# A hybrid attention and mixture kernel: half-height transposes, quarter-array state products, and a new order of the attention pass

**Profile.** How to read it: one execution, slowest core, us unless ns; L and a number is a source line. 1 busy time by engine, 2 the same in 40 slices (tenths; PEclk the granted TensorE clock), 3 DMA queues, 4 the chain that set the end, 5 groups by cost and what they waited for, 6 DMA issues and landing times. The chain is left out here.

```text
span 3589.1 us, 112119 instructions
## 1 busy us (share of the span) xinstructions
PE 3325.1 (93%) x46704; PEld 2526.8 (70%) x46704; DVE 2399.5 (67%) x5853; ACT 1915.5 (53%) x3886; POOL 1238.7 (35%) x1044
## 2 busy tenths in 40 slices
PE   4999999999999999799969999999999999976998
PEld 3777777777777777577746777777677776754776
DVE  3666666565665566677657777777777777756775
ACT  2555555555555555466545544555544555524665
POOL 3333333333333333255513322333222333323554
PEclk9999999999999999899979999999999999988999
DMA  2000000000000000133300000000000000002333
GB/s 92 31 27 30 30 25 30 28 30 27 31 25 30 25 25 28 51 113 108 111 24 10 3 17 3 3 17 3 17 3 3 17 3 3 3 2 75 110 113 107
DMA packets 75808, 128.52 MB, mean 36 GB/s; under 512 B 11312, under 2 KB 21040, under 8 KB 74928
## 3 DMA queue, kind: packets, MB, share of 16 engines
q1 hardware_dynamic: 75312, 121.36, 10.4%
HBM read 85.15 MB, written 2.62 MB: 24 GB/s over the span
## 5 line engine op out<-in xcount | busy, mean ns | idle before, releaser
L677 ACT ACTIVATE a_prob<-a_s,a_shift,a_scale 128x128 f32<-128x128 f32 (+3 forms) x512 | 311.6, 613 | 468.7 <-DVE a_shift L763 468.7
L1766 POOL TENSOR_TENSOR ffn_weighed<-ffn_silu,ffn_shares 128x512 f32<-128x512 f32 x256 | 332.6, 1301 | 264.9 <-ACT ffn_silu L1730 242.3
L976 POOL TENSOR_TENSOR t_rstd<-t_var_eps,minus_half 128x4 f32<-128x4 f32 x96 | 97.6, 1017 | 764.4 <-DVE t_var_eps L1339 764.4
L412 POOL TENSOR_TENSOR a_k_sin<-a_k_swap,sin_swap 128x512 f32<-128x512 f32 x64 | 81.2, 1268 | 679.6 <-DMA a_k_swap<-a_k_own 679.6
L1259 ACT COPY t_num<-t_n 128x512 f32<-128x512 f32 x96 | 56.2, 585 | 465.0 <-PE t_n L1055 464.4
L1882 DVE TENSOR_TENSOR ffn_ps_u<-ffn_weighed,ffn_ps_u 128x512 f32<-128x512 f32 x256 | 177.4, 693 | 153.8 <-POOL ffn_weighed L1766 152.6
L1406 DVE TENSOR_TENSOR t_mixed<-t_s,upto 128x512 f32<-128x512 f32 x384 | 238.3, 683 | 16.1 <-PE t_s L1031 14.4
L1730 ACT ACTIVATE ffn_silu<-ffn_ps_g 128x512 f32<-128x512 f32 x272 | 163.1, 600 | 129.4 <-PE ffn_ps_g L1620 112.9
L760 DVE TENSOR_REDUCE a_neg_max<-a_s 128x2 f32<-128x256 f32 (+3 forms) x256 | 208.7, 815 | 32.1 <-PE a_s L577 30.4
L593 PE MATMUL a_t<-ident,a_prob 128*128 128x128 f32 x1280 | 204.1, 282 | 22.7 <-ACT a_prob L677 14.8
L1715 ACT CAST ffn_h_hi<-ffn_ps_u 128x512 fp32r<-128x512 f32 x272 | 159.4, 586 | 121.9 <-DVE ffn_ps_u L1882 117.2
(11 more groups left out here) (231 smaller groups left out, 8857.2 us busy)
## 6 DMA issues: line engine op xcount, KB each, us to landing
ffn_shares<-ffn_spread SPq DMA_DIRECT2D x256, 256.0 KB, 3.2
a_k_swap<-a_k_own SPq DMA_DIRECT2D x128, 128.0 KB, 2.1
a_y_swap<-a_y_own SPq DMA_DIRECT2D x128, 128.0 KB, 2.0
a_staged<-in_pairs SPq DMA_DIRECT2D x8, 384.0 KB, 2.9
t_next<-in_t_w SPq DMA_DIRECT2D x12, 256.0 KB, 3.2
t_next_rows<-in_t_rows SPq DMA_DIRECT2D x6, 448.0 KB, 4.2
x<-in_x SPq DMA_DIRECT2D x8, 256.0 KB, 4.9
out<-x SPq DMA_DIRECT2D x1, 2048.0 KB, 8.7
```

What stands on the lines that cost most here:

```text
L677: nc.scalar.activation(prob[c % 2][h][:, 0:(c + 1) * P], ps[f"s{h}"][:, 0:(c + 1) * P], ACT.Exp, bias=shift[:, k:k + 1], scale=scale[slot. ...
L1766: nc.gpsimd.tensor_tensor(weighed[n % 2][:], silu[n % 2][:], shares[k % RING][:], ALU.mult).then_inc(weighed_done, 1)
```

**Timings so far.**

- median of 3 runs: 3592.13 us (3590.35 to 3594.06)
- profiled execution, its own time: 3590.85 us
- its span in the trace: 3589.1 us
- mean granted clock of TensorE: 0.977 of full speed
- TensorE matmul busy: 3325.1 us, 93%, 46704 instructions
- VectorE busy: 2399.5 us, 67%, 5853
- ScalarE busy: 1915.5 us, 53%, 3886
- GpSimd busy: 1238.7 us, 35%, 1044
- a_t<-ident,a_prob transposes (L593): 1280, 204.1 us busy
- a_z<-a_probT,a_tok products (L606): 2560 records, 197.5 us busy

**Computes.**

```python
def step(SK_state, inp):            # a chunk of 128 tokens
    q, kk, vk = inp
    ok = jnp.einsum('bhni,bhnj->bhnij', kk, vk)
    SK = jnp.cumsum(ok, axis=2) + SK_state[:, :, None]
    norm = jnp.sqrt(jnp.sum(SK * SK, axis=(-2, -1), keepdims=True)) + 1e-08
    y = jnp.einsum('bhni,bhnji->bhnj', q, SK / norm)
    return (SK[:, :, -1], y)
Qr, Kr = _rotary(Qn), _rotary(K)    # Qn: the y of all chunks
attn = softmax(where(tril, Qr @ Kr.T / sqrt(64), -inf))
out = (attn @ V).reshape(B, N, H * HD) @ w_out + b_out
# attention b, per layer: phi(q), phi(k) by exp features, causal linear attention, norm, ffn
scores = where(tril, Qp @ Kp.T, 0.0)
num = scores @ V + Qp @ kv_before
out = num / (scores.sum(-1) + Qp @ ksum_before + 1e-6)
```

**Modification.**

- **Half-height transposes.** In T (attention a), keys and nums (attention b), each 128x128 transpose becomes two, of 64 input rows each, which go to two PSUM banks in turn. The copies behind them write every other 64 columns.
- **State part.** The result of head h for y (n = 0) lies in the other head's partitions, that for z (n = 1) in its own; y has bank a0 for itself and z bank a1. Ys becomes 32 matmuls of 64 columns in place of 16 of 128; the work inside the chunks is cut in two steps, Yi and Yj, of 16 matmuls of 64 columns each in place of 16 of 128. Keys and scores of a take the heads in swapped partitions, and so do the weights of k, on the host.
- **Output.** The reciprocal row sums are no longer spread on GpSimd, transposed on TensorE and multiplied into headsT. ScalarE copies bank z to headsT; the output product runs for each head by itself, K = 64, into banks a2 and z, and VectorE adds each 128x128 piece to x scaled by its reciprocal.
- **Order.** S2 comes ahead of St, T1 behind it; S3 ahead of W0 and T2, inc ahead of W1 and W2; the orders of ScalarE and VectorE are changed to match, and T0 and T1 fill both t banks.

```diff
@@ -212,12 +212,12 @@
...
-    SLOT = ("P0 T3 S0 P1 W3 inv P2 S1 L outs T0 P3 weights T1 St Xn S2 W0 Yi W1 Ys T2 S3 W2 inc").split()
-    LEAD = "X P0 P1 P2 L P3 Xn St Yi Ys inc".split()
-    ACT = "P0 T3 S0 P1 inv P2 S1 T0 P3 T1 S2 Ys T2 S3".split()
-    DVE = "W3 S0 inv S1 L outs P3 weights St S2 Ys S3 inc rot scale".split()
-    FILLS = dict(X="", Xn="", Yi="", P0="a0 a1", P1="a2 a0", P2="a1 a2", L="a0 a1", P3="a0 a1", St="a2",
-                 Ys="a0 a1", inc="a2", inv="t0", outs="a2", T0="t0", weights="", T1="t1", T2="t0 t1", T3="t0 t1",
+    SLOT = ("P0 T3 S0 P1 W3 inv P2 S1 L outs T0 P3 weights S2 Xn St T1 Yi Yj Ys S3 W0 T2 inc W1 W2").split()
+    LEAD = "X P0 P1 P2 L P3 Xn St Yi Yj Ys inc".split()
+    ACT = "P0 T3 S0 P1 P2 inv S1 T0 P3 S2 Ys T1 T2 S3".split()
+    DVE = "S0 W3 S1 L outs S2 St P3 weights Ys S3 inc rot scale".split()
+    FILLS = dict(X="", Xn="", Yi="", Yj="", P0="a0 a1", P1="a2 a0", P2="a1 a2", L="a0 a1", P3="a0 a1", St="a2",
+                 Ys="a0 a1", inc="a2", inv="", outs="a2 z", T0="t0 t1", weights="", T1="t0 t1", T2="t0 t1", T3="t0 t1",
                  **{f"S{c}": "s0 s1" for c in range(TILES)},
...
@@ -283,26 +283,20 @@
...
             ps[f"a{n}"], ps[f"s{n}"] = ps_a[:, n, :], ps_s[:, n, :]
-        yz = ps_a[:].rearrange("p s (c a n) -> p s c a n", c=TILES, a=2)
...
@@ -455,6 +444,20 @@
...
+                    def side(h, n):
+                        return rows(h if n else 1 - h)
+                    def intra(part):
+                        for c in range(TILES):
+                            for half in range(2):
+                                n = half ^ part
+                                for h in range(2):
+                                    t = nc.tensor.matmul(yz[side(h, n), n, c, half, :],
+                                                         tokens[rows(half), c, h * HD:(h + 1) * HD],
+                                                         lin[h][rows(half), c, n, :], start=part == 0 and c == 0, stop=False,
+                                                         skip_group_check=True)
+                        t.then_inc(s["y_intra"], 1)
                     tokens = tok[slot.parity_in]
...
@@ -514,25 +517,26 @@
...
                             ready(f"a{half}", "P3")
+                        intra(0)
+                    elif step == "Yj":
+                        wait(pe, "y_intra", slot, 1)
+                        pe.nop(nofuse=True)
+                        intra(1)
+                    elif step == "Ys":
+                        ready("a2", "St")
+                        wait(pe, "y_intra", slot, 2)
+                        pe.nop(nofuse=True)
                         for c in range(TILES):
                             for half in range(2):
-                                for h in range(2):
-                                    t = nc.tensor.matmul(yz[rows(h), half, c, :, :],
-                                                         tokens[rows(half), c, h * HD:(h + 1) * HD],
-                                                         lin[h][rows(half), c, :, :], start=c == 0, stop=False,
-                                                         skip_group_check=True)
-                        t.then_inc(s["y_intra"], 1)
-                    elif step == "Ys":
-                        ready("a2", "St")
-                        wait(pe, "y_intra", slot, 1)
-                        pe.nop(nofuse=True)
-                        for half in range(2):
-                            for c in range(TILES):
-                                for h in range(2):
-                                    t = nc.tensor.matmul(yz[rows(h), half, c, :, :], state[rows(h), c, half, :],
-                                                         qv[rows(h), c, :, rows(half)], start=False, stop=c == TILES - 1,
-                                                         skip_group_check=True)
-                            t.then_inc(filled[f"a{half}"], 1)
+                                for n in range(2):
+                                    for h in range(2):
+                                        t = nc.tensor.matmul(yz[side(h, n), n, c, half, :], state[rows(h), c, half, :],
+                                                             qv[rows(h), c, n, rows(half)], start=False,
+                                                             stop=c == TILES - 1 and half == 1, skip_group_check=True)
+                                    if c == TILES - 1 and half == 1:
+                                        t.then_inc(filled[f"a{n}"], 1)
                     elif step == "inc":
...
@@ -543,23 +547,17 @@
...
-                    elif step == "inv":
-                        pe.wait_ge(s["wide"], slot.of("out") + 2)
-                        free("t0")
+                    elif step == "outs":
+                        pe.wait_ge(made_out, slot.layer + 2)
+                        banks = ("a2", "z")
+                        for bank in banks:
+                            free(bank)
                         for c in range(TILES):
-                            t = nc.tensor.transpose(ps["t0"][:, c * P:(c + 1) * P],
-                                                    inv_wide[:, 2 * c:2 * c + 2, :].rearrange("p h d -> p (h d)"),
-                                                    mem["ident"][:])
-                        t.then_inc(filled["t0"], 1)
-                    elif step == "outs":
-                        pe.wait_ge(emptied["z"], slot.fill("z", "inv") + 1)
-                        pe.wait_ge(made_out, slot.layer + 2)
-                        free("a2")
-                        for c in range(TILES):
-                            t = nc.tensor.matmul(ps["a2"][:, c * P:(c + 1) * P], headsT[:, c * P:(c + 1) * P],
-                                                 w_o[:], start=True, stop=True)
-                        t.then_inc(filled["a2"], 1)
+                            for h, bank in enumerate(banks):
+                                t = nc.tensor.matmul(ps[bank][:, c * P:(c + 1) * P], headsT[rows(h), c * P:(c + 1) * P],
+                                                     w_o[rows(h), :], start=True, stop=True)
+                                if c == TILES - 1:
+                                    t.then_inc(filled[bank], 1)
                     elif step[0] == "S":
                         c = int(step[1])
...
@@ -570,30 +568,30 @@
...
-                            nc.tensor.matmul(ps[f"s{h}"][:, 0:(c + 1) * P], query[slot.parity][rows(h), own],
-                                             keys[slot.parity][rows(h), 0:(c + 1) * P], start=True, stop=False)
...
                         for half in range(2):
                             for h in range(2):
...
                                                      start=False, stop=half == 1)
                                 if half:
...
-                        n = c + 1
-                        banks = plan.FILLS[step].split()
+                        for bank in ("t0", "t1"):
+                            free(bank)
                         for h in range(2):
-                            bank, at = banks[h % len(banks)], (h * n if len(banks) == 1 else 0)
                             wait_emptied(pe, f"s{h}", slot, f"S{c}") if c < TILES - 1 else wait_free(pe, f"s{h}", slot, "T3")
-                            if at == 0:
-                                free(bank)
-                            for j in range(n):
-                                t = nc.tensor.transpose(ps[bank][:, (at + j) * P:(at + j + 1) * P],
-                                                        prob[c % 2][h][:, j * P:(j + 1) * P], mem["ident"][:])
-                            if len(banks) == 2 or h == 1:
-                                t.then_inc(filled[bank], 1)
+                            for j in range(c + 1):
+                                at = (h * (c + 1) + j) * HD
+                                for half in range(2):
+                                    t = nc.tensor.transpose(ps[f"t{half}"][:, at:at + HD],
+                                                            prob[c % 2][h][rows(half), j * P:(j + 1) * P],
+                                                            mem["ident"][rows(half), rows(half)])
+                                    if h == 1 and j == c:
+                                        t.then_inc(filled[f"t{half}"], 1)
                     elif step[0] == "W":
                         c = int(step[1])
...
@@ -652,20 +650,18 @@
...
-                        full("a1")
-                        nc.scalar.copy(by_half(y_own), yz[:, :, :, 0, :]).then_inc(emptied["a0"], 1)
+                        nc.scalar.copy(y_own[:], ps["a0"]).then_inc(emptied["a0"], 1)
                     elif step == "inv":
-                        full("t0")
...
+                        act.wait_ge(filled["z"], slot.fill("z", "inv") + 1)
...
                     elif step[0] == "T":
                         c = int(step[1])
```

(98 more changed lines are left out.)

16 lines of the change are left out of this document (2 added, 14 removed).

**Forecast.** The prediction took TensorE to bound both attention stages. About -1.05 us a pass times 64 (-67), -12 in the second stage and -10 from the order took 3592.13 to 3503 us; range 3435 to 3580.

**After the run.** Faster: a run takes 2.2% less time than it did.

The changed kernel takes 3511.13 us (median of 4 runs, 3504.93 to 3516.65) against 3591.24 us beside it: a ratio of 0.9776, 95% interval 0.9762 to 0.9791, so 80 us less. The forecast was 3503 us. Ratios use fast runs alone: one of the ten runs of the kernel before with the new output alone took 11086 us, at a granted clock of 0.514, and is not in its ratio.

The account below looks back on a forecast made before the run.

Parts of the forecast that it names:

- TensorE is the bound, price the change in TensorE time.: Both attention stages: TensorE busy 1287.94 of 1320 and 1305.29 of 1400 us, VectorE has room, so only TensorE time is priced.
- State part, forecast -0.6 for Ys and +0.2 for Yi and Yj a pass: Attention a: Ys on four quarters takes 1.3 us, saving 0.6 a pass; Yi and Yj take 1.3 for 1.1, costing 0.2.
- Transposes, forecast 0.03 us each on 20 a pass: Attention a: two half-height transposes side by side take near 0.11 us for 0.145, saving 0.6 us a pass.
- the forecast's 0.145: Time of one full transpose in us, taken as 0.87/6 from the profile rows.
- the terms of a pass: Attention a: Ys -0.6, Yi and Yj +0.2, transposes -0.6, inv -0.5, output product +0.25; stated sum about -1.05 us.
- The strongest way to the other side: Half-height transposes don't overlap and headsT delays the output product by 0.5; time near 3635 us; slower was given 0.12.
- Output, forecast -0.5 for inv and +0.25 for two products: Attention a: four transposes of inv go, saving 0.5 us a pass; eight output rounds of 0.16 cost 0.25 more.
- Attention b, forecast 12 us of a possible 24: Second stage: 16 transposes a pass halved, -0.5 us times 48 is -24, of which waits eat some, leaving -12.
- The new order, forecast to take idle time away: Inc ahead of W1 and W2, S3 ahead of T2: takes some of a pass's 0.5 us idle, -10 us.
- VectorE's 1 us more a pass: Eight scaled adds for one multiply and one add cost VectorE about 1 us a pass, hidden by TensorE's length.

**Why the forecast time was right, and where its reasons were not.**

**The cause of the measured gain.** 80 us went: by the traces 73 in attention a, whose pass fell from 21.77 to 20.64 us, and about 10 in attention b. The main cause is the state part (the state products in four quarters of the array, y and z in a PSUM bank each). Put alone into the kernel before, it takes 41 us off (ratio 0.9887); half-height transposes of the probabilities alone take nothing off (1.0018, interval 1.0004 to 1.0033), nor does the new output (0.9993). The state part works because it shortens TensorE's work and a chain of other engines at once. From Ys, the step with the products of the state, through the copy of y, the product for z, the running sum, the maximum of S3's scores and the exponentials to T3, the last transposes, the pass took 6.98 us and, with that part alone, 5.87. Ys is the first link of the chain and itself shorter (1.90 to 1.09 us). With y and z in banks of their own VectorE starts z 0.13 us after ScalarE starts on y and not 0.68, which is 0.55 more. The running sum gives 0.34 back, as it takes 1.56 us for 1.23. Yi and Yj, the products inside the chunks, give 0.46 back. By TensorE's own steps alone (-0.81 and +0.46 a pass) it would be 22 us of the 41; neither half of the part, the smaller Ys or the separate banks, ran alone. Some 25 us of the 80 (80 less 41 and the 13 that attention b is worth when undone) come only in company: with the chain shorter the half-height transposes count, and undoing them in the changed kernel costs 30 us. How those 25 us split between transposes, output and order wasn't measured; the order by itself, undone, is 6 us, within noise.

**"TensorE is the bound, price the change in TensorE time."** This step failed. A busy share of 98% hid it: TensorE was busy, but between Ys and T3 it had only 0.36 us less to do than a chain through ScalarE and VectorE takes, and stood ahead of T3 for it. With the transposes at half height alone, TensorE had 33 us less to do (1209.30 to 1176.38 us from 60 to 1300) and the kernel was not faster. The waits it stood at were in the profile before, small ones ahead of the transposes and inc.

**State part, forecast -0.6 for Ys and +0.2 for Yi and Yj a pass, 26 us.** The direction was right and the size small: 41 us alone. TensorE itself got -0.81 and +0.46, net close to the forecast, where the wait between Yi and Yj was left out; so was the shorter way to the running sum, and with it most of the difference.

**Transposes, forecast 0.03 us each on 20 a pass, 38 us.** They overlapped better than priced: a pair takes 0.068 us in a run of eight pairs, where a full one takes 0.133 (the forecast's 0.145 was read from lengths, which overlap). In a run of two pairs there was no such gain: 0.27 us for 0.14. The worth was 0 alone, where the time saved between Ys and T3 turned into waits for the running sum (at inc, the step that needs it) and for the probabilities, and 30 us in the changed kernel, where part of it still stands ahead of inc.

The Trainium skill, page "TensorE: Matmul & The Clock Gate", Part 3 (Packing small matmuls), says that matmuls on different row groups of the array run side by side, and so do loads with them; the trace agrees, with that 0.068 us. The Trainium skill, page "TensorEngine Tiling (Array Packing)", warns under PSUM Bottleneck that tiling speeds up TensorE but not the emptying of PSUM. The trace agrees in part: the transposes alone took 33 us of work from TensorE and no time from the kernel, and the chain that they ran into reads PSUM in the copy of y (0.59 us) and the maximum of S3's scores (1.20), but the running sum (1.23) works in SBUF.

**The sum.** That the total came near is luck: the transposes and the output gave less alone than forecast, and the state part more. An error in adding helped, too: the terms of a pass (-0.6, +0.2, -0.6, -0.5, +0.25) add to -1.25 us and not to the -1.05 that was used, so the forecast's own terms give 3490 us and not 3503. The strongest way to the other side, no overlap in the array, didn't happen; the terms given for it (+1.1 and +0.5 a pass of attention a and +0.9 of attention b, with 0.6 and 0.5 gained) add to some 3667 us and not 3635.

**Output, forecast -0.5 for inv and +0.25 for two products, 16 us.** Here the transposes of the reciprocal sums (step inv) go and the output product is cut in two. Alone it gave nothing that can be measured (-2.5 us, interval across zero). inv was 0.41 us, but the projection behind it (P2) then takes 0.20 longer, with waits for ScalarE's copies, and the stretch from the output product to the end of T1 is 0.17 us longer, 0.10 of it in the two products.

**Attention b, forecast 12 us of a possible 24, the rest eaten by waits.** Right: undoing it costs 13 us (0.9811 against 0.9776), and in the traces TensorE's busy time there fell by 20.6 us and its idle time rose by 11.

**The new order, forecast to take idle time away, 10 us.** The time is in keeping, the way isn't. With the order of before in the changed kernel it takes 6 us more, within noise, but TensorE's idle time didn't go: 58.1 of 1250 us with the old order, 65.1 with the new one (32.1 of 1320 in the kernel before). Six of eight passes gain by the new order, 20.2 us for 20.8. The two at a pair's change lose: VectorE's new order puts the making of the next weights (0.48 and 1.77 us) ahead of the product for z, TensorE then stands 2.5 to 3.0 us ahead of inc, and the two passes take 22.2 and 21.8 us for 21.1 and 20.2. Against the other six that is some 3.5 us a pair, 25 us of the time after, which is an estimate, as no run moved the weights back alone. Moving inc behind W1 and W2 didn't help (9 us more, at the edge of noise): W2 then waits for the copies of T2. VectorE's 1 us more a pass (the scaled adds) was taken as hidden; no run has it apart from the rest of the output.

**The clock, not in the forecast.** The granted clock in attention a was 1.00 before, is 0.99 now, and 0.97 in the changed kernel with the old state part, where TensorE stands ahead of inc for 1.4 us at the median: in one pass after 1.42 us of idle time it fell to 0.50 for about 3 us. That kernel is as slow as the one before (0.9997); with inc moved behind W1 and W2 its clock is 1.00 again and it takes 40 us less. By its trace the 23 passes with a fallen clock are 0.9 us longer than the others, so about half of the 40 us is the clock and half the wait. In the changed kernel the clock fell behind six of the seven long waits at a pair's change, and those next passes took 21.7 to 22.9 us; behind the seventh it didn't, and the next pass took 20.1.

**What to carry to other kernels.**

When an engine is busy for 98% of a stage and still stands at short waits, lay out one pass from such a wait back through all engines before pricing an edit: work taken from the busy engine inside a stretch that another chain also fills was worth nothing here until the chain was shortened. Test a compound change both ways, each part alone and each part undone; the transposes here are worth 0 or 30 us and the state part 41, 79 or 30, by what stands beside them. Put work behind the step that produces a long chain's input, and check what the step moved there waits for itself. When steps are put in a new order, look at a pass that does the rare work too (here new weights, once in eight passes), and not only at a typical one.

**What the runs showed of the hardware.**

- The running sum on VectorE takes 1.22 us in the 40 passes of the kernel before in which GpSimd does nothing beside it, and 1.46 at the median in the changed kernel (1.56 with the state part alone), where it runs while GpSimd splits the next x. In the pass at 750 us GpSimd's subtraction, which starts during the sum, takes 2.01 us and not 1.27. The Trainium skill, page "SBUF — State Buffer", section Who interferes with whom, has VectorE and GpSimd share a port pair that one of them holds at a time, and the lengths fit that; no run here took GpSimd's work away. So the sum, which the new state part starts sooner, seems to have met GpSimd's work, and lost 0.24 to 0.34 us of the chain.
- In the output product two matmuls of K = 64 in different row halves, with 128 columns, go together, and such pairs of records stand 0.106 us apart, but the first 0.21 us, behind matmuls of 64x64; one full K = 128 record takes 0.124. The two products of half depth cost 1.09 us for all four tiles, 0.10 more than the one of full depth.
- TensorE's clock and a single idle time don't go together simply. With the old state part in the changed kernel, an idle time of 1.42 us ahead of a light step (32 records of 2 columns in 0.36 us) was followed by a granted clock of 0.50; the clock was at that level for part of 23 of 61 passes. In the changed kernel a wait of 2.49 us ahead of the same step, in a stretch of 3 us with TensorE busy for 0.51, was not: the clock stayed at 1.00 (rows below). In the kernel before, whose longest wait ahead of that step was 1.2 us from 200 to 1250 us, it stayed at 1.00 there.

```profile
709.00:712.00 3.00, 0.51 (x38) 0.38 (x34) 2.97 (x3) 0.86 (x2) 1.38 (x2) 1.00 0.21 79
712.00:715.00 3.00, 3.00 (x43) 2.28 (x34) 2.86 (x6) 2.04 (x6) 1.86 (x1) 1.00 0.03 5
```
